# Second attention layer: heads renumbered so that the output projection gives rows, keys placed like queries, 1 - gate multiplied into the values

## What was changed

Within a segment and a pair of heads the numbers of the heads change, so that the attention turned by PE can be the stationary operand of the output projection: its result comes as rows, and the copy by ACT and the transpose back fall away. To place tokens in the new order, each chunk of a key or query fill is three matmuls (128, 256 and 128 columns) where it was two of 256. Keys are placed with the positions in the order of the queries, and the values are stored to vd permuted to match, in four transfers where there was one. `1 - gate` is multiplied into the values when they are copied to v_stage, so both the attention and the memory carry it; the gate applied to the memory becomes therefore `gate / (1 - gate)`, which is `exp(beta)`, held below 2^86. POOL's multiplication by `1 - gate` falls away.

```diff
@@ -52,6 +52,7 @@
 TIE_DOWN = 1.0 - 2.0 ** -24
+ODDS_TOP = 2.0 ** 86
 
@@ -78,7 +79,7 @@
         gate_diag = sb("gate_diag", [P, GH, DK])
-        one_less_gate = sb("one_less_gate", [P, GH, DK])
+        one_less_gate = sb("one_less_gate", [P, DK])
         x1_all = sb("x1_all", [P, TILES, DIM])
@@ -172,9 +173,9 @@
         b1_r = rows[0:EXPERTS * FB, 5856:5984]
-        gate_e = rows[:, 5984:6504]
+        gate_e = rows[:, 5984:5984 + DK + GH]
         w_p = rows[:, 6504:7624]
-        beta_bc = rows[:, 7624:8144]
+        beta_bc = rows[:, 7624:7624 + DK + GH]
         wo_v = wo_r.rearrange("p (c h v) -> p c h v", h=2, v=DK)
@@ -274,15 +275,15 @@
                 sp.dma_start(wd_r, t.L1_ffn_w_down).then_inc(load.blocked, 16)
+                beta_rows = t.L1_attn_betas.rearrange("a h b v -> h (a b v)").unsqueeze(1).to_broadcast([HEADS1, T4, DK])
+                for s_ in range(2):
+                    sp.dma_start(beta_bc[s_ * DK:(s_ + 1) * DK, 0:DK], beta_rows).then_inc(load.betas, 16)
                 beta = t.L1_attn_betas.rearrange("a (j k) b v -> k j (a b v)", k=4)
                 for s_ in range(2):
-                    lanes = slice(s_ * DK, (s_ + 1) * DK)
                     for g in range(2):
-                        sp.dma_start(beta_bc[lanes, 0:512].rearrange("p (j g v) -> p g j v", g=2, v=DK)[:, g],
-                                     beta[2 * g + s_].unsqueeze(0).to_broadcast([DK, PAIRS, DK])).then_inc(load.betas, 16)
                         with nc.allow_non_contiguous_dma(reason="1024 numbers, once"):
-                            sp.dma_start(beta_bc[lanes, 512:520].rearrange("p (j g) -> p g j", g=2)[:, g],
-                                         beta[2 * g + (s_ + g) % 2].rearrange("j v -> v j"),
+                            sp.dma_start(beta_bc[s_ * DK:(s_ + 1) * DK, DK:DK + GH].rearrange("p (j g) -> p g j", g=2)[:, g],
+                                         beta[2 * ((s_ + g) % 2) + g].rearrange("j v -> v j"),
                                          allow_slow_non_contiguous=True).then_inc(load.betas, 16)
@@ -480,8 +481,8 @@
                     act.activation(dst, bank[PLAIN_BANKS[n % len(PLAIN_BANKS)]][:, 0:P], ACT.Copy).then_inc(mo.plain_kept, 1)
-                act.wait_ge(load.betas, 128)
-                act.activation(gate_e, beta_bc, ACT.Exp, scale=-1.0).then_inc(mo.gate_exp, 1)
+                act.wait_ge(load.betas, 96)
+                act.activation(gate_e, beta_bc, ACT.Exp).then_inc(mo.gate_exp, 1)
                 for c, (e, cols, _) in enumerate(chunks):
@@ -653,14 +654,13 @@
                         v.wait_ge(mo.const_made, 12)
-                        v.tensor_scalar(gate_e, gate_e, 1.0, None, ALU.add).then_inc(mo.gated, 1)
+                        v.tensor_scalar(gate_e, gate_e, ODDS_TOP, None, ALU.min).then_inc(mo.gated, 1)
                         v.wait_ge(mo.gated, 3)
-                        v.reciprocal(gate_e, gate_e).then_inc(mo.gated, 1)
+                        v.tensor_scalar(one_less_gate[:], gate_e[:, 0:DK], 1.0, None, ALU.add).then_inc(mo.gated, 1)
                         v.wait_ge(mo.gated, 4)
                     if c == first_chunk[3] + 1:
-                        v.tensor_scalar(one_less_gate[:].rearrange("p g v -> p (g v)"), gate_e[:, 0:512], -1.0, 1.0,
-                                        ALU.mult, ALU.add)
-                        v.tensor_copy(gate_col[:], gate_e[:, 512:520]).then_inc(mo.gated, 1)
+                        v.reciprocal(one_less_gate[:], one_less_gate[:])
+                        v.tensor_copy(gate_col[:], gate_e[:, DK:DK + GH]).then_inc(mo.gated, 1)
                         v.wait_ge(mo.gated, 5)
@@ -1194,10 +1194,8 @@
         att_mem = sb1("att_mem", [P, GH, DK])
-        att_dot = sb1("att_dot", [P, GH, DK])
         att = sb1("att", [P, 2, GH, DK])
-        att_t = sb1("att_t", [P, 2, CH // 2, 2, DK])
-        y_t = sb1("y_t", [P, P])
+        att_t = sb1("att_t", [P, 2, CH // 2, 2, HEADS1, T4])
         y_ffn = sb1("y_ffn", [P, DIM])
@@ -1220,13 +1218,13 @@
             "rden_done", "dot_done", "dm_done", "z_done", "rz_done", "mem_done", "diag_done", "gb_done", "mem_g_done",
-            "neg_q_done", "exp_q_done", "sq_done", "om_done", "rsq_done", "att_mem_done", "gated_done", "att_done",
-            "a_turned", "att_t_done", "y_done", "y_t_done", "y_turned", "y_scaled", "out_done", first=s_range.start)
+            "neg_q_done", "exp_q_done", "sq_done", "om_done", "rsq_done", "att_mem_done", "att_done",
+            "a_turned", "att_t_done", "y_done", "y_scaled", "out_done", first=s_range.start)
         stores, _ = semaphores("att_out", "stored", first=a_range.stop)
...
         v_in = (a.v_in0, a.v_in1, a.v_in2, a.v_in3)
-        vd = nc.dram_tensor("vd", (BATCH * TOK, CH * DK), F32, kind="Internal").ap()
+        vd = nc.dram_tensor("vd", (BATCH * TOK // T4, CH * T4 * DK), F32, kind="Internal").ap()
         SEGMENTS = BATCH * NSEG
@@ -1245,10 +1243,6 @@
             return r.rearrange("p n g (c u) -> p c (n g) u", u=T4)[:, 2 * f:2 * f + 2]
-
-        def placed_keys(r, f):
-
-            return r.rearrange("p n g (u c) -> p c (n g) u", u=T4)[:, 2 * f:2 * f + 2]
 
@@ -1272,17 +1266,19 @@
                     sp.wait_ge(a.kept_dve, i + 1)
-                    sp.dma_start(vd[b * TOK + f // 2 * P:b * TOK + (f // 2 + 1) * P, f % 2 * 512:(f % 2 + 1) * 512],
-                                 v_stage[:, i % 2, :]).then_inc(v_stored[i % 2], 16)
+                    heads = vd[(4 * b + f // 2) * P // T4:(4 * b + f // 2 + 1) * P // T4].rearrange("r (c u w) -> u r c w", u=T4, w=DK)
+                    for u in range(T4):
+                        sp.dma_start(heads[u, :, f % 2 * CH // 2:(f % 2 + 1) * CH // 2],
+                                     v_stage[u:P:T4, i % 2, :].rearrange("r (c w) -> r c w", w=DK)).then_inc(v_stored[i % 2], 16)
 
...
                         for done in v_stored:
-                            sp.wait_ge(done, 16 * (m // 2 + 1))
+                            sp.wait_ge(done, 64 * (m // 2 + 1))
                     if m >= RING:
...
                         sp.wait_ge(a.dm_done, m - RING + 1)
-                    heads = vd[m * SEG:(m + 1) * SEG].rearrange("(j g l u) (c w) -> g l (u c) j w", g=2, l=2, u=T4, w=DK)
+                    heads = vd[m * HEADS1:(m + 1) * HEADS1].rearrange("(j l g) (c w) -> g l c j w", g=2, l=2, w=DK)
                     for g in range(2):
@@ -1317,9 +1313,11 @@
                         c = 2 * f + k
-                        for h, halves in enumerate((tokens[:, :, 0:4:3, :], tokens[:, :, 1:3, :])):
-                            mm = pe.matmul(fill_bank(b, p)[HALVES[h], k * 256:(k + 1) * 256],
-                                           (wq_t, wk_t)[what][:, c * DK:(c + 1) * DK], halves, start=True, stop=True)
+                        weights = (wq_t, wk_t)[what][:, c * DK:(c + 1) * DK]
+                        to = fill_bank(b, p)[:, k * 256:(k + 1) * 256].rearrange("p (m g u) -> p m g u", g=2, u=T4)
+                        pe.matmul(to[HALVES[1], :, 0, :], weights, tokens[:, :, 2, :], start=True, stop=True)
+                        pe.matmul(to[HALVES[0]], weights, tokens[:, :, 0:4:3, :], start=True, stop=True)
+                        mm = pe.matmul(to[HALVES[1], :, 1, :], weights, tokens[:, :, 1, :], start=True, stop=True)
                     mm.then_inc(a.proj_done, 1)
@@ -1398,10 +1396,11 @@
                 def turn_att(m):
-                    pe.wait_ge(a.att_done, m + 1)
+                    pe.wait_ge(a.dot_done, m + 1)
                     if m:
...
                     if has_memory(m):
+                        pe.wait_ge(a.att_done, rows_so_far(m))
                         pe.wait_ge(a.att_mem_done, rows_so_far(m))
@@ -1412,14 +1411,9 @@
                     for c in range(CH // 2):
-                        mm = pe.matmul(bank[7][:, 0:P], wo_t[:, c, :],
-                                       att_t[:, i % 2, c].rearrange("p g (m w) -> p m g w", w=2 * T4),
+                        mm = pe.matmul(bank[7][:, 0:P], att_t[:, i % 2, c].rearrange("p m g u -> p (m g u)"), wo_t[:, c, :],
                                        start=(c == 0), stop=(c == CH // 2 - 1))
                     mm.then_inc(a.y_done, 1)
-
-                def turn_back(i):
-                    pe.wait_ge(a.y_t_done, i + 1)
-                    pe.transpose(bank[7][:, 0:P], y_t[:], ident[:]).then_inc(a.y_turned, 1)
 
@@ -1437,8 +1431,6 @@
                     turn_probs(m)
-                    if m >= 4 and m % 2 == 0:
-                        turn_back(m // 2 - 2)
                     if has_memory(m - 1):
@@ -1460,11 +1452,9 @@
                 spread_gate(last)
-                turn_back(TILE_PAIRS - 2)
                 memory_rows(last)
...
                 out_rows_of(TILE_PAIRS - 1)
-                turn_back(TILE_PAIRS - 1)
 
@@ -1475,7 +1465,7 @@
                         act.wait_ge(a.sq_done, (NSEG - 1) * (b - 1))
```

(42 more changed lines are left out.)

## The computation

```python
q = (x @ Wq.T).reshape(B, n_seg, H, SEG, DK)      # H = 16, SEG = DK = DV = 64
k = (x @ Wk.T).reshape(B, n_seg, H, SEG, DK)
v = (x @ Wv.T).reshape(B, n_seg, H, SEG, DV)
...
gate = jax.nn.sigmoid(betas)                       # one row of 64 values a head
...
sq = elu(q) + 1.0
sk = elu(k) + 1.0
z = z + sk.sum(axis=-2, keepdims=True)
scores = jnp.einsum('bhsd,bhtd->bhst', q, k) * scale
att_dot = jnp.einsum('bhst,bhtv->bhsv', softmax(scores), v)
att_mem = jnp.einsum('bhsd,bhdv->bhsv', sq, mem) / jnp.einsum('bhsd,bhdv->bhsv', sq, z)
mem = mem + jnp.einsum('bhsd,bhsv->bhdv', sk, v)
att = gate * att_mem + (1.0 - gate) * att_dot
y = att.reshape(B, SEG, H * DV) @ Wout.T
```

## The kernel as it stood

| what | before |
|---|---|
| median of 3 runs | 1537.49 us (1527.47 to 1538.78) |
| profiled execution | 1537.1 us, span 1535.4 us |
| PE busy | 1197.4 us (78%) |
| DVE busy | 907.0 us (59%) |
| ACT busy | 834.0 us (54%) |
| POOL busy | 386.0 us (25%) |
| mean granted TensorE clock | 0.91 |
| vd from v_stage | 64 issues of 256 KB |

### Profiler output for the unedited kernel

One profiled execution on the slowest core, in us unless ns is written; L12 is line 12 of the kernel. 1 busy time (PEld: TensorE's weight loads), 2 busy tenths in 40 slices (PEclk: granted clock), 3 DMA queues, 4 the chain that ended last, 5 costly groups with the idle time before them and its releaser, 6 DMA issues. The chain is left out here.

```text
span 1535.4 us, 35023 instructions
## 1 busy us (share of the span) xinstructions
PE 1197.4 (78%) x14065; PEld 719.3 (47%) x14065; DVE 907.0 (59%) x2165; ACT 834.0 (54%) x1361; POOL 386.0 (25%) x324
## 2 busy tenths in 40 slices
PE   6549885477888797887864788888888888888765
PEld 5327674122233333333332456666656665665554
DVE  6750322234676667777656257676667676767663
ACT  1204341466666676666731266666666666666553
POOL 2016001222221223122110013332323333333342
PEclk9999997688788898989975799999999999999997
DMA  9201200000000000000000031222222212222210
GB/s 273 56 6 57 55 27 26 1 8 6 14 1 13 7 6 13 0 13 0 14 14 1 35 91 55 60 57 56 61 60 59 59 55 57 57 60 61 53 27 7
DMA packets 120063, 60.64 MB, mean 39 GB/s; under 512 B 77576, under 2 KB 108658, under 8 KB 119920
## 3 DMA queue, kind: packets, MB, share of 16 engines
q1 hardware_dynamic: 117872, 54.92, 12.8%
q0 software_dynamic: 2048, 3.71, 0.9%
HBM read 33.53 MB, written 25.56 MB: 38 GB/s over the span
## 5 line engine op out<-in xcount | busy, mean ns | idle before, releaser
L963 ACT ACTIVATE probs<-ps 128x1024 f32<-128x1024 f32 x256 | 251.6, 1028 | 43.5 <-PE ps L803 42.8
L817 PE MATMUL ps<-probs,v_aug 128*32 128x512 f32 x1024 | 154.0, 677 | 0.7 <-ACT probs L963 0.7
L1558 POOL TENSOR_TENSOR att<-att,att_mem 128x512 f32<-128x512 f32 x56 | 71.3, 1272 | 287.4 <-DVE att_mem L1622 287.4
L803 PE MATMUL ps<-qk_t 32*128 32x512 f16 x512 | 101.8, 425 | 39.6 <-ACT probs L963 37.3
L1552 POOL TENSOR_TENSOR att<-att_dot,one_less_gate 128x512 f32<-128x512 f32 x64 | 83.9, 1311 | 135.7 <-DVE att_dot L1604 135.7
L803 PEld LDWEIGHTS ps<-qk_t 32*128 32x128 f16 x512 | 23.4, 92 | 187.7 <-ACT probs L963 110.7
L1499 ACT ACTIVATE prob<-prob 128x512 f32<-128x512 f32 x64 | 40.4, 631 | 127.2 <-DVE prob L1593 127.2
L1488 ACT ACTIVATE att_t<-ps 64x256 f32<-64x256 f32 x256 | 96.5, 377 | 22.6 <-PE ps L1407 17.9
L497 ACT ACTIVATE x<-ps,b_t 128x512 f32<-128x512 f32 (+2 forms) x88 | 50.3, 585 | 100.0 <-PE ps L443 98.8
L1676 DVE SCALAR_TENSOR_TENSOR sk<-ps,sk 128x512 f32<-128x512 f32 x64 | 44.3, 692 | 93.5 <-ACT sk L1517 93.5
L1479 ACT ACTIVATE k_t<-ps 128x512 f32<-128x512 f32 x64 | 66.8, 1044 | 45.1 <-PE ps L1321 44.9
(11 more groups left out here) (276 smaller groups left out, 2671.6 us busy)
## 6 DMA issues: line engine op xcount, KB each, us to landing
vd<-v_stage SPq DMA_DIRECT2D x64, 256.0 KB, 2.0
v_rows<-vd SPq DMA_DIRECT2D x256, 64.0 KB, 2.5
xs<-zeros SPq DMA_DIRECT2D x1, 2240.0 KB, 10.7
rows<-xs SPq DMA_DIRECT2D x7, 320.0 KB, 5.8
ys<-rows SPq DMA_DIRECT2D x7, 320.0 KB, 2.5
x<-in_L_attn_x SPq DMA_DIRECT2D x8, 256.0 KB, 4.4
x_b<-in_L_attn_x SPq DMA_DIRECT2D x8, 256.0 KB, 2.9
out<-x_all SPq DMA_DIRECT2D x32, 64.0 KB, 1.5
```

The costliest lines, as they stand in the source:

```text
L803: mm = pe.matmul(bank[2 * (m % 2) + k], qk_t[rows_j, g, 1, kb * P:(kb + 1) * P], qk_t[rows_j, g, 0, :], start=True, stop=True)
L817: mm = pe.matmul(bank[4][32 * j:32 * j + 32, :], v_aug[:, kb, g * HG + j, :], probs0[:, (m - 1 + j // 2) % 4, j % 2 * TOK:(j % 2 + 1) * TO ...
L963: act.activation(probs0[:, m % 4, :], ps[:, 2 * (m % 2):2 * (m % 2) + 2, :].rearrange("p a n -> p (a n)"), ACT.Exp, scale=SCALE0).then_inc ...
L1558: g.tensor_tensor(att[:, m % 2], att[:, m % 2], att_mem[:], ALU.add).then_inc(a.att_done, 1)
```

## Timing with the edit

About level: a run takes 0.47% more time than it did.

The kernel after the change takes 1540.26 us (median of 20 runs, 1531.35 to 1548.26), the kernel before 1532.07 us (20 runs, 1524.73 to 1538.78). The ratio is 1.0047, with a 95% interval of 1.0026 to 1.0067: slower by half a per cent, 8.2 us by the medians. The ratios in this document compare executions in the faster of the chip's two states alone.

A forecast was written before the change was run, and what follows sets the result against it. The prediction took PE, nearly always busy in the second layer's loop, as the bound. Terms of 8, 2 and 1 us more and 3 and 1 us less came to 7 us more: 1545 us, range 1524 to 1566.

The forecast's parts named there:

- largest term: Second layer's loop: key and query fills with twelve PE instructions instead of eight were to add 8 us.
- What the change removes lies beside the path: Second layer's loop and tail: removed POOL, ACT and transpose work mostly off PE's path; 3 us and 1 us less.
- 3 were forecast: Second layer's loop: transpose back removed, 0.27 us gained in an estimated 12 segments where PE is the later one.
- forecast 1: Tail of the kernel: one copy and one transpose fewer, 1 us less.
- The third matmul leaves PE's column halves idle: Key and query fills: strict-order issue would add 0.27 us a fill; half taken, 8 us in loop, 2 in first batch.
- Four small stores delay the first values by 1 us: Second layer's first loads of values: four small stores for one were to delay them by about 1 us, an estimate.
- The way to the other side, 1518 us: Loop: halves overlap fully, removed transposes and freed ACT and DVE time save 0.3 us a segment; over 1% faster 0.15.

## Afterwards

### Why the prediction was right, and by which wrong step

The forecast was 1545 us, within 1524 to 1566, with no change of over 1% as the likeliest case: 7 us on top of the 1537.5 us then known. The kernel after took 1540.26 us against 1532.07 us, 8.2 us more, a ratio of 1.0047 (1.0026 to 1.0067). That the sum came so close is luck: its largest term stood for a loss that does not exist, and a real cost of much the same size was missing.

Three terms are used below. The loop is the stretch of the second layer from its first to its last output projection. Pauses are stops of PE inside a run of scores or values matmuls while it waits for no other engine; each falls where one block of 256 PE instructions ends and the next has not arrived. "At equal clock" is an estimate from 146 runs, by a line through their times and mean granted clocks.

- **What the change removes lies beside the path: right, and worth even less than forecast.** POOL works 85 us less, ACT 32 us, DVE 35 us. The wait of PE for mem_g, the gated memory, grew from 18.9 to 22.2 us in the loop, so a part of the removed transposes turned into waiting. Without its pauses the loop takes 591.6 us before and 587.8 after. Over eight traces this rest grows by about 0.4 us for each us at 1.2 GHz; with that taken out (30.1 us before, 23.7 after), a gain of about 1 us is left where 3 were forecast. The end of the kernel is shorter by 0.8 us, forecast 1.
- **The third matmul leaves PE's column halves idle, 8 us in the loop and 2 in the first batch: wrong, and this is the step that failed.** A query fill takes 1.01 us after and 1.02 us before, and the first batch's fills up to the first scores 25.8 us for 25.9. In strict order a quarter would have been lost; here 128 columns ahead of 256 cost nothing. What the extra instructions do cost is supply: with the three-matmul fills put alone into the old kernel, the pauses rose from 13.1 to 19.5 us and the kernel took 1.0029 times as long (1.0004 to 1.0053).
- **Four small stores delay the first values by 1 us: right in direction, too small, and blind to the main effect.** At the start it is 1.8 us. In each of the 56 segments that store values, though, the four stores hold the transfer queue for 2.57 us instead of 0.33, so the loads behind them run until the scores begin, when PE's next block of instructions is often fetched. The prediction put the stores in the loop at nothing, without a reason. The values were in time; the instructions were late.
- **The way to the other side, 1518 us, was half right.** The halves do overlap fully, but the freed ACT and DVE time did not shorten the loop.

The main cause of the measured outcome is the splitting of the store of values into four small transfers. With one store put back and not one PE instruction changed (the values then land at the wrong positions), the second layer took 669.6 us for 681.0, the pauses 18.2 us for 23.6, and the ratio to before was 1.0012 (0.9981 to 1.0043). That interval overlaps with the one of the whole change; at equal clock the one store is 7.6 us faster (5.9 to 9.3). The pauses are 5.4 us of that and the earlier start 2.0 us. With the store split in four in the kernel before and nothing else changed, it became slower by 1.0047 (1.0014 to 1.0079), 6.7 us at equal clock (5.3 to 8.1). And with the loads merely moved ahead of the four stores the pauses fell to 18.3 us; the ratio, 1.0034 (1.0005 to 1.0062), did not separate from that of the change, but at equal clock it is 4.9 us faster (3.3 to 6.5). Why the instruction packets start later behind the loads was not seen packet by packet.

The third matmul is the second cause: taken out of the kernel after (two heads are then exchanged), it gave back 5.0 us at equal clock (3.3 to 6.7; second layer 676.4 us for 681.0), and added to the kernel before it cost 5.1 us (3.7 to 6.5; second layer 674.2 us for 671.6). The two causes add up: 7.6 and 5.1 us, for 12.1 us (10.9 to 13.3) that the whole change costs at equal clock. As their intervals overlap, that the stores are the larger one is likely rather than certain. For the rest of the change this leaves nothing which these runs can tell from zero. The measured 8.2 us are fewer than 12.1 because the kernel after ran at a mean clock of 0.915 for 0.912; whether that is chance or comes with the change stays open.

### What to carry to other kernels

A transfer that is early enough for its data can still be in the way of others: of the transfers behind it in the queue, and of the packets that bring the busiest engine its instructions. Where the profile gives "issue" inside a run of equal small matmuls, count the engine's instructions, its waits among them: if the gaps fall on one remainder of 256, a dense run of small instructions outruns the supply, and the remedies to try are fewer instructions there, or no heavy small-packet traffic just before it. And when one busy total falls by tens of microseconds on engines beside the path, look first at what the change adds to the queues that no busy total counts.

### What the runs showed of the hardware

- PE gets its instructions in packets of 16 KB, 256 instructions each. The traces show this by the size of the packets and by the pauses, which all lie at one remainder of 256. From the start of such a packet until PE went on, where it had stopped, it took 2.2 to 2.9 us (mean 2.44 in before, 2.58 in after), while PE gets through 64 instructions of scores in about 0.55 us.
- Matmuls on two halves of the columns overlapped fully with 128 columns of one half ahead of 256 of the other: a fill of 12 matmul instructions in 1.01 us, one of 8 in 1.02 us.
- A store of 256 KB held the queue for 0.33 us as one transfer in 2 KB pieces, 1.72 us as four in 2 KB pieces, and 2.57 us as four in 256 B pieces.
- DVE's operation on q_t and sq_t, both in SBUF, took 1.36 us beside POOL's multiplication and 0.68 us without it. The Trainium skill, SBUF — State Buffer, section Who interferes with whom, says that a DVE instruction with two SBUF inputs contends with a GpSimd instruction that reads SBUF; the trace agrees, halving the time once that POOL instruction was gone. It gave the kernel nothing, since DVE then waited longer for ACT's exponential of the keys (59.7 us in the window of 300 us for 41.6).
